# Moving the 8x8 block transform of a convolution layer ahead of its pointwise product

### What does this kernel compute?

```python
# layer 0; x is (4, 64, 256, 256), HID = 170, P = 8
h = einsum('oi,bihw->bohw', w_in, group_norm(x))        # 1x1 product, 64 -> 3 * 170 channels
gate, x_sp, x_fr = split(h, 3, axis=1)
sp = depthwise_conv3x3(x_sp, w_dw)
f = rfft2(x_fr in blocks of 8x8 pixels)                 # forward block transform
fr = irfft2(f * fft_weight)                             # a weight per channel and frequency
x = x + einsum('oi,bihw->bohw', w_out, gelu(gate) * (sp + fr))
# layer 1: scans over rows and columns with matrix products; untouched
```

### What does the change do?

The 1x1 product and the block transform are both linear, one over channels and one over pixels, so their order can be swapped. A pixel-major, block-ordered copy of `x` (`xT`, laid out on the host) is loaded for each tile. TensorE transforms the 64 raw channels in plain fp32 (`forward`, 16 products of 64x64 stationary by 64 columns a tile), ScalarE takes out the coefficients and subtracts the mean from the first one (`coefficients`), and TensorE multiplies by `w_in` (`point`, 16 products of 64x64 stationary by 170 columns a tile, in two steps). The weights product `z` becomes two instructions of 128x680. `xb`, `XF` and their copies go. The freed bank 7 pairs with bank 6, and `wout` moves into bank 4, which it shares with `finv42`.

```diff
-    k["k_Rfwd"] = Rb.T
+    Rt = np.concatenate([R, R], 0).reshape(2, 64, 64).transpose(0, 2, 1).reshape(128, 64).copy()
+    Rt[:, 0] = 1.0 / 64
+    k["k_Rfwd"] = Rt
+    sel[0] = 8.0 * sel[0]
...
-    Rblk, R42, Rfwd = at("Rblk", [128, 64]), at("R42", [128, 128]), at("Rfwd", [128, 128])
-    WP = [at(f"WP{i}", [128, NWP], F32R) for i in range(2)]
+    off_r = base0 + 10496
+    Rblk, R42, Rfwd = at("Rblk", [128, 64]), at("R42", [128, 128]), at("Rfwd", [128, 64])
+    WP = [at(f"WP{i}", [128, W_FR], F32R) for i in range(2)]
+    FR = at("FR", [128, HID])
...
-    xb = [at(f"xb{i}", [128, 1024], F32R) for i in range(2)]
+    off_x = offset[0]
+    xh = [at(f"xh{i}", [128, 4, 2, 64]) for i in range(2)]
+    offset[0] = off_x + 8192
     xr = [at(f"xr{i}", [128, 8, 128], F32R) for i in range(2)]
-    XF = [at(f"XF{i}", [128, 2 * HID]) for i in range(2)]
+    offset[0] += 2752
...
+    XT = [at(f"XT{i}", [128, 512]) for i in range(3)]
+
+    ps = [nc.alloc_psum_tensor(f"ps{i}", [128, 512], F32) for i in range(6)]
+    ps67 = nc.alloc_psum_tensor("ps6", [128, 2, 512], F32)
+    ps += [ps67[:, i, :] for i in range(2)]
...
+    def load_xt(e, b, t):
+        if t >= NT:
+            return
+        if t >= 3:
+            e.wait_ge(sem["fa"], NT * b + t - 2)
+        elif b:
+            e.wait_ge(sem["fa"], NT * b)
+        e.dma_start(XT[t % 3][:], a["xT"][b, t]).then_inc(sem[f"xt{t % 3}"], 16)
+
+    def xt_there(e, b, t):
+        e.wait_ge(sem[f"xt{t % 3}"], 16 * (XTS[t % 3] * b + t // 3 + 1))
...
+            load_xt(e, b, 2 * st + 6)
+            load_xt(e, b, 2 * st + 7)
...
+    def slot(k):
+        p, j = divmod(k, 2)
+        return 4 * (p // 2) + 2 * j + p % 2
+
     def l0_pe(e, b):
         def w(part, c, n):
             return WP[part][:, c:c + n]
 
-        def xs(t, c):
+        def forward(t):
             if t >= NT:
                 return
-            n = 4 * t + c
-            if c == 0:
-                e.wait_ge(sem["xb"], NT * b + t + 1)
-            if n:
-                e.wait_ge(sem["z"], 4 * NT * b + n)
-            for j in range(2):
-                k = 128 * (2 * c + j)
-                for p in range(2):
-                    ins = e.matmul(ps[6][:, HID * j:HID * j + HID], xb[t % 2][:, k:k + 128], w(p, W_FR, HID),
-                                   start=(p == 0), stop=(p == 1))
+            xt_there(e, b, t)
+            if t:
+                e.wait_ge(sem["z"], 2 * (NT * b + t) - (2 if t > 1 else 0))
+            if t == 2:
+                e.wait_ge(sem["xh"], NT * b + 2)
+            for k in range(8):
+                p, j = divmod(k, 2)
+                for i in range(2):
+                    hf = slice(64 * i, 64 * i + 64)
+                    ins = e.matmul(ps[6 + i][64 * j:64 * j + 64, 64 * p:64 * p + 64], XT[t % 3][hf, 64 * k:64 * k + 64],
+                                   Rfwd[hf, :], start=True, stop=True, skip_group_check=True)
+            ins.then_inc(sem["fa"], 1)
+
+        def point(t, h):
+            if t >= NT:
+                return
+            if h:
+                e.wait_ge(sem["z"], 2 * (NT * b + t) + 1)
+            else:
+                e.wait_ge(sem["xh"], NT * b + min(t + 2, NT) if t else NT * b + 1)
+            for p in range(2):
+                for j in range(2):
+                    hf = slice(64 * j, 64 * j + 64)
+                    for i in range(2):
+                        ins = e.matmul(ps[6 + j][64 * i:64 * i + 64, HID * p:HID * p + HID],
+                                       xh[t % 2][hf, 2 * h + p, i, :], FR[hf, :], start=True, stop=True,
+                                       skip_group_check=True)
             ins.then_inc(sem["xs"], 1)
-
-        def fs(t, c):
-            if t >= NT:
-                return
-            n = 4 * t + c
-            e.wait_ge(sem["xf"], 4 * NT * b + n + 1)
-            e.matmul(ps[6][:, 0:2 * HID], Rfwd[:], XF[n % 2][:], start=True, stop=True).then_inc(sem["fs"], 1)
 
         def gate(t, i):
             e.wait_ge(sem["uc"], 3 * (NT * b + t) + i + 1)
...
         def finv(t):
             for k in range(8):
-                if k % 2 == 0:
-                    e.wait_ge(sem["z"], 4 * (NT * b + t) + k // 2 + 1)
+                if k % 4 == 0:
+                    e.wait_ge(sem["z"], 2 * (NT * b + t) + k // 4 + 1)
                 for i in range(2):
                     hf = slice(64 * i, 64 * i + 64)
                     o = ps[2 + i][:].rearrange("p (r k c) -> p r k c", r=8, k=8)[:, :, k, :]
                     for q in (slice(0, 64), slice(64, 128)):
-                        ins = e.matmul(o[q], Z[t % 2][hf, k, q], Rblk[hf, :], start=False, stop=(k == 7))
+                        ins = e.matmul(o[q], Z[t % 2][hf, slot(k), q], Rblk[hf, :], start=False, stop=(k == 7))
                     if k == 7:
                         ins.then_inc(sem["fi"], 1)
 
         def finv42(t):
-            e.wait_ge(sem["z"], 4 * (NT * b + t) + 4)
-            if t:
-                e.wait_ge(sem["ad"], NT * b + t)
+            o42 = ps[4 if t < NT - 1 else 5]
+            e.wait_ge(sem["z"], 2 * (NT * b + t) + 2)
+            if t == NT - 1:
+                e.wait_ge(sem["ge42"], NT * (b + 1))
+            elif t:
+                e.wait_ge(sem["x1"], NT * b + t)
             R = R42[:].rearrange("k (p a i w) -> k p a i w", p=2, a=4, i=2)
             for k in range(8):
                 for p in range(2):
-                    o = ps[4][64 * p:64 * p + HL, :].rearrange("p (a i k w) -> p k a i w", a=4, i=2, k=8)
-                    ins = e.matmul(o[:, k], Z[t % 2][:, k, 128:HID], R[:, p], start=True,
+                    o = o42[64 * p:64 * p + HL, :].rearrange("p (a i k w) -> p k a i w", a=4, i=2, k=8)
+                    ins = e.matmul(o[:, k], Z[t % 2][:, slot(k), 128:HID], R[:, p], start=True,
                                    stop=True, skip_group_check=True)
             ins.then_inc(sem["fi42"], 1)
 
...
+            if t < NT - 1:
+                e.wait_ge(sem["ad"], NT * b + t + 1)
...
-                e.matmul(ps[7][64 * p:64 * p + 64, :], woA, m[:, p], start=True, stop=False, skip_group_check=True)
+                e.matmul(ps[4][64 * p:64 * p + 64, :], woA, m[:, p], start=True, stop=False, skip_group_check=True)
...
         for t in range(NT):
             if t:
                 gate(t, 0)
                 gate(t, 1)
                 conv(t, 0, range(2, 5))
-            xs(t + 1, 0)
+            forward(t + 2)
             if t:
-                conv(t, 1, range(3))
-            fs(t + 1, 0)
-            if t:
-                conv(t, 1, range(3, 5))
+                conv(t, 1, range(5))
             finv(t)
-            xs(t + 1, 1)
+            point(t + 1, 0)
             if t:
                 gate42(t)
-            fs(t + 1, 1)
             pointwise(t + 1, 0)
             pointwise(t + 1, 1)
-            xs(t + 1, 2)
             if t == NT - 1:
                 finv42(t)
             wout(t - 1)
-            fs(t + 1, 2)
             pointwise(t + 1, 2)
             conv(t + 1, 0, range(1))
-            xs(t + 1, 3)
+            point(t + 1, 1)
             if t < NT - 1:
                 finv42(t)
             conv(t + 1, 0, range(1, 2))
-            fs(t + 1, 3)
         wout(NT - 1)
...
-        def xf(t, c):
+        def coefficients(t):
             if t >= NT:
                 return
-            n = 4 * t + c
-            e.wait_ge(sem["xs"], 4 * NT * b + n + 1)
-            if n >= 2:
-                e.wait_ge(sem["fs"], 4 * NT * b + n - 1)
-            e.activation(XF[n % 2][:], ps[6][:, 0:2 * HID], ACT.Copy).then_inc(sem["xf"], 1)
+            e.wait_ge(sem["fa"], NT * b + t + 1)
+            if t >= 2:
+                e.wait_ge(sem["xs"], 2 * (NT * b + t - 1))
+            v = xh[t % 2][:].rearrange("c p i k -> c i p k")
+            u = ps67[:, :, 0:256].rearrange("c i (p k) -> c i p k", p=4)
+            e.activation(v[:, :, :, 1:64], u[:, :, :, 1:64], ACT.Copy)
+            e.activation(v[:, :, :, 0:1], u[:, :, :, 0:1], ACT.Identity, bias=nm).then_inc(sem["xh"], 1)
...
-                for i in range(2):
-                    c = 64 * i + 1 - p
-                    dst = xb[t % 2][hf, :].rearrange("c (k i r w) -> c i r k w", k=8, i=2, r=8)[:, i]
-                    src = P[t % 2][p][hf, 1:9, c:c + 64].rearrange("c r (k w) -> c r k w", w=8).bitcast(F32)
-                    ins = e.activation(dst, src, ACT.Copy)
-            ins.then_inc(sem["xb"], 1)
...
         for t in range(NT):
             ge(t, 0)
             ge(t, 1)
-            xf(t + 1, 0)
             fh42(t - 1)
+            coefficients(t + 2)
             if b and t in (0, 1, 2, 4):
                 for i in (0, 1) if t in (0, 2) else (2, 3):
                     interleave(e, b - 1, NG - 2 + (t >= 2), i)
             if t >= 3 and t % 2:
                 columns((t - 3) // 2)
-            xf(t + 1, 1)
             ge42(t)
             uc(t + 1, 0)
             uc(t + 1, 1)
-            xf(t + 1, 2)
```

(120 more changed lines are left out.)

### What does the profiler show before the change?

The page is one execution under the profiler, slowest core; times in us unless marked ns, Lnnn a source line. Parts: engine busy times, 40 slices in busy tenths (PEclk is TensorE's granted clock), DMA queues, the critical chain, the costliest instruction groups (busy, mean ns, idle before and its releaser), DMA issues.

```text
span 9990.8 us, 185091 instructions
## 1 busy us (share of the span) xinstructions
PE 9274.8 (93%) x71718; PEld 6465.7 (65%) x71718; DVE 8185.9 (82%) x11975; ACT 6225.9 (62%) x10071; POOL 1663.5 (17%) x1824
## 2 busy tenths in 40 slices
PE   1899998999899998998989999899998999989998
PEld 1677765656577775565667777565566777746565
DVE  7788888888688887988868888887986888888786
ACT  0566656566666665556766666655676666665666
POOL 0000002333300000333320000133341000023334
PEclk9999999999999999999999999999999999989999
DMA  3677767575677676658567767756666666674755
GB/s 104 150 147 143 144 126 233 177 244 159 158 150 147 142 144 160 204 173 252 160 152 147 147 142 143 208 166 196 209 181 125 134 131 128 122 240 155 232 175 157
DMA packets 1333108, 1650.89 MB, mean 165 GB/s; under 512 B 845180, under 2 KB 1077260, under 8 KB 1246988
## 3 DMA queue, kind: packets, MB, share of 16 engines
q1 hardware_dynamic: 1332236, 1639.05, 65.1%
HBM read 785.79 MB, written 514.86 MB: 130 GB/s over the span
## 4 chain that ended last, share of the span: by engine, by line
PE 80%; DVE 11%; issue 4%; ACT 3%; DMA 1%; SPq 1%; POOL 0%; DVEq 0%; ACTq 0%; POOLq 0%
PE ps L822 15%; PE ps L1758 14%; PE ps L1771 7%; PE ps L789 6%; PE ps L1782 5%; PE ps L780 5%; PE ps L836 4%; PE ps L1408 3%; PE ps L855 3%; PE ps L880 3%; PE ps L867 3%; PE ps L816 2%; PE ps L883 2%; PE ps L796 2%; DVE S L1542 2%
## 5 line engine op out<-in xcount | busy, mean ns | idle before, releaser
L1151 DVE SCALAR_TENSOR_TENSOR F<-U,LW,F 106x512 f32<-106x512 f32 x2048 | 1536.1, 750 | 54.5
L1758 PE MATMUL ps<-fp,Dwr 128*128 128x512 f32 x6144 | 1549.0, 401 | 1.8 <-DVE tt L1528 1.8
L1758 PEld LDWEIGHTS ps<-fp,Dwr 128*128 128x128 f32 x6144 | 1114.9, 188 | 618.4 <-ACT x L1847 290.5
L1129 DVE TENSOR_TENSOR Z<-ps,LW 128x340 f32<-128x340 f32 x1024 | 522.9, 511 | 745.1 <-PE ps L789 725.5
L1847 ACT ACTIVATE x<-ps,cst 128x512 f32<-128x512 f32 x512 | 351.8, 687 | 1039.9 <-PE ps L1771 1035.6
L822 PE MATMUL ps<-P,WP 128*128 128x512 f32 x3072 | 905.0, 417 | 31.6 <-DMA H<-P 31.6
L822 PE MATMUL ps<-H,WP 128*128 128x512 f32 x3072 | 916.9, 420 | 0.0
L949 ACT ACTIVATE XF<-ps 128x340 f32<-128x340 f32 x1024 | 466.4, 455 | 684.3 <-PE ps L780 683.6
L1771 PE MATMUL ps<-XP,Cwr 128*128 128x512 f32 x3072 | 807.1, 399 | 82.6 <-DVE XP L1893 82.6
L789 PE MATMUL ps<-XF,Rfwd 128*128 128x340 f32 x2048 | 799.2, 472 | 21.0 <-ACT XF L949 20.6
L1069 POOL TENSOR_SCALAR xo<-xo 64x512 f32<-64x512 f32 x4 | 6.0, 1499 | 4839.9 <-DVE xo L1185 4839.9
(11 more groups left out here) (301 smaller groups left out, 19378.7 us busy)
## 6 DMA issues: line engine op xcount, KB each, us to landing
H<-P SPq DMA_DIRECT2D x512, 585.0 KB, 7.2
raw<-x SPq DMA_DIRECT2D x240, 640.0 KB, 11.5
fx_d<-fx SPq DMA_DIRECT2D x112, 1024.0 KB, 6.5
fl_d<-fp SPq DMA_DIRECT2D x112, 1024.0 KB, 6.9
fp<-fl_d SPq DMA_DIRECT2D x112, 1024.0 KB, 6.6
fx<-fx_d SPq DMA_DIRECT2D x112, 1024.0 KB, 5.4
x1h_d<-xo SPq DMA_DIRECT2D x256, 256.0 KB, 9.0
x1v_d<-xo SPq DMA_DIRECT2D x512, 128.0 KB, 8.0
```

What stands on the lines that cost most here:

```text
L1129: e.tensor_tensor(Z[t % 2][:, 2 * c:2 * c + 2, :].rearrange("p a b -> p (a b)"), ps[6][:, 0:2 * HID], Wt, ALU.mult).then_inc(sem["z"], 1)
L1151: ins = e.scalar_tensor_tensor(o, u, wd[0:106, i:i + 1], o, ALU.mult, ALU.add)
L1758: ins = e.matmul(bank(m)[:], Dwr[:, w, c:c + 128], fq[n % 2][x][:, s2, :], start=(s2 == 0 and w == 0 and x == 0), stop=False)
```

### How long did it take before?

| | value |
|---|---|
| median of 3 runs | 9992.77 us |
| span of the profiled execution | 9990.8 us |
| TensorE (PE) busy | 9274.8 us, 93% |
| VectorE (DVE) busy | 8185.9 us, 82% |
| ScalarE (ACT) busy | 6225.9 us, 62% |
| chain that ended last, PE's share | 80% |
| DMA queue q1, share of 16 engines | 65.1% |

### What was predicted before the run?

TensorE alone bounds the first layer at 18.46 us a tile; after the change VectorE is as slow, at 16.2 to 16.6 us. Saving 2.0 us on 256 tiles, 510 us, gives 9,480 us, range 9,400 to 9,600 us.

### Did it help?

The kernel now needs 3.2% less time.

The changed kernel takes 9676.03 us, the median of 4 runs (9668.99 to 9678.73), against 9993.68 us for the kernel before, beside which it was timed: a ratio of 0.9683, with a 95% interval of 0.9669 to 0.9697. It is faster by 318 us, and lies above the predicted range, whose upper end was 9,600 us; the saving is 0.62 of the 510 us that were forecast.

What follows compares the result with a forecast made beforehand.

Steps and rivals of the forecast that it cites:

- That TensorE alone set the pace before: First layer, kernel before: inverse transforms of successive tiles start 18.46 us apart, with TensorE busy 599.92 of 600 us.
- That 64x64 products share the array: Quarter-array fp32 products run some three at once: `forward` costs 0.55 us, `point` 1.1 to 1.5 us a tile.
- The forecast's way to a slower program: 170-column quarter products don't run together: 4.5 and 0.55 us against 4.3 removed; about 10,200 us with bank-4 stall; slower 0.04.
- That TensorE drops to 16.0 or 16.1 us a tile: First layer: removing the products at L780 and L789 and adding quarter products lowers TensorE by about 2.4 us a tile.
- That VectorE would be as slow and set 16.2 to 16.6 us: First layer: two `z` of about 0.85 us leave VectorE 15.5 us; with short inverse-transform waits, 16.2 to 16.6 us a tile.
- That the DMA queue costs some tenths of a microsecond: The queue's 8.37 us of column stores may delay a row load now and then; some tenths of a us allowed.
- That the DMA share would rise towards 0.85: DMA share rises from 0.71 towards 0.85 with the shorter tile and 256 KB more.
- The rival that the added bytes slow the transfers: Follow-up rival: with 256 KB more per tile, `H` lands late whenever issued; 9,640 to 9,680 us; no chance given.

### Why was the prediction too low?

The main cause of the gain is the work taken from TensorE, and the main cause of the shortfall is the order in which one engine issues the DMAs. Both are shown. The queue's engine works through the tiles in pairs, and for each tile it issues a row load: the copy of the normalised rows (`H<-P`) that the 390-column products of TensorE wait for. The program went from 9993.7 to 9676.0 us; with only the odd tile's row load moved ahead of two of the four column stores it took 9467.2 us, 521 us less than the kernel before (9988.6 us beside it). So the shorter TensorE work is worth 521 us and the late row load takes 209 us of it back, 0.8 us a tile over 256 tiles. Those 209 us are two things: 152 us more of waiting for the load on TensorE (155.6 against 3.9 us), and 56 us that the same products took longer (8792.1 us busy against 8735.8), some 29 us of them (an estimate) at a lower granted clock behind 19 of the waits.

**That TensorE alone set the pace before: right.** It was busy for 599.92 of 600 us. With the row load in time it is at 600.00 of 600 again.

**That 64x64 products share the array: right.** The forecast read 32 products of 64 columns in 1.09 us as quarters running together, and estimated 1.1 to 1.5 us for the sixteen 170-column products of a tile. Issued twice, they cost 1.15 us a tile more, 72 ns each, about a quarter of the 285 ns that 170 columns take on the whole array (half of 0.57 us for 340). At their place in the chain they take 0.58 and 0.74 us, 1.3 us a tile. The Trainium skill, page "TensorEngine Tiling (Array Packing)", section "Key Properties", says that different tiles of the array can load weights and multiply in parallel; the 72 ns agree with four at once. The forecast's way to a slower program, where quarters run one after another at 4.5 us a tile, is thereby refuted.

**That TensorE drops to 16.0 or 16.1 us a tile: 0.3 us too little.** The tile is 16.38 us. Removed were 4.3 us; added were 1.32 us and, for the block transform, 0.62 us, which would make 16.1 us. The rest shows at the places where TensorE goes back from quarter to whole-array products, and the forecast had no term for it. First the kernel before, then the one with the row load moved:

```profile
915.00 0.72 PE ps L843 x3
```

```profile
914.22 0.89 PE ps L890 x3
```

In the chain the three products behind a group of `point` take 0.89 us, where the same three took 0.72 us when they stood behind whole-array products; the twelve behind `forward` take 3.04 us instead of 2.90 (2.19 and 0.71). So these two returns cost 0.31 us a tile, 80 us in all. No run took the returns out, so that the switch is their cause is read from the place, not tested. On the way in it is the same: a group of `point` behind the quarter products of the inverse transform takes 0.58 us, one behind whole-array products 0.74 us. The Trainium skill, page "TensorEngine Tiling (Array Packing)", section "Key Properties", says that a change of the tiling mode drains TensorE; the 0.14 to 0.17 us at these places agree with that.

**That VectorE would be as slow and set 16.2 to 16.6 us: wrong as a cause, and near the number by luck.** The weights product took 861 ns, as forecast (0.85 us), and VectorE is busy 15.7 us a tile with the row load in time (575.08 us over 36.6 tiles). But when every 170-column product was issued twice, 1.15 us more a tile for TensorE alone, the whole of it came out in the time, 290 us. VectorE is close, not limiting. The forecast saved 2.0 us a tile, and with the row load in time 521 us over 256 tiles is 2.04 us. That fits because the 0.4 us that the forecast added for VectorE stood in for the 0.3 us that it lacked on TensorE.

**That the DMA queue costs some tenths of a microsecond: this is the step that failed.** The forecast saw the 8.37 us of column stores and allowed some tenths of a microsecond for a row load delayed now and then. The delay cost 0.8 us a tile, the whole of the 209 us. The load was late in nearly every second tile (114 waits in 128 pairs), and TensorE then stood still for 1.3 us on average (22.7 us in 17 waits, 700 to 1300 us) and 1.68 us ahead of 931.58 us. The forecast read the length of the column stores but didn't set the queue engine's whole sequence against the new tile. In the kernel before, the odd tile's row load came 18.4 us after the even one's (905.27 to 923.69 us), just when its data were there (923.66 us, where VectorE's copy of `P` ended); the engine had finished the column stores at 922.50 us, 17.2 us after it began the sequence. Without the two added loads the sequence takes 17.8 us in the new kernel, with them 19.7 us, and 20.2 us in the kernel before. At a tile of 18.46 us that still fits with the landing time: the kernel before with these loads added took 9991.85 us, ratio 1.0001. At 16.38 us it doesn't. The sum is this, from the trace of the changed kernel: the even load is issued at 903.08 us and used from 913.35; one tile of 16.38 us later, at 929.7 us, TensorE wants the odd one, which is issued at 922.82 and lands at 931.5. Issued 1.7 us sooner it would have been in time, which is an estimate of some 18 us for the longest sequence that this tile bears; its data had been ready since 919.4 us. The 17.8 us without the added loads almost fit (3.7 us of waits in 600 us, against 22.7).

**That the DMA share would rise towards 0.85: right, but it isn't what costs.** With the row load moved the share is 0.84, higher than the changed kernel's 0.79, and the time is 209 us less. The rival that the added bytes slow the transfers falls with this: without the added loads the kernel took 9456.4 us, only 11 us less than with them in a better order, though some waits were left in it, and the row loads landed after a median of 7.2 us, against 7.1 us with the added bytes. The Trainium skill, page "DMA: Bandwidth & Descriptors", section "Queues, rings and completion order", says that on each DMA engine descriptors of a queue are consumed in ring order; what is seen here comes ahead of that, on the issuing engine, whose column stores held it for 9.9 us (912.81 to 922.72 us) with the row load behind them. No run here tells how much of that hold is a full queue.

### What carries over to other kernels?

When a tile gets shorter, write down the sequence of the engine that issues the DMAs, with the length of each issue and the moment each one's data are ready, and compare it with the new tile, not the old one: a delay that costs nothing at one pace (ratio 1.0001) costs 209 us at a faster one. A load that someone waits for belongs ahead of stores that nobody waits for yet. An added load has to be placed by who needs it next: the same two loads a few issues too late made the program 5.3% slower than the kernel before.

### What else the runs showed of the hardware

With the two added loads issued behind the odd tile's row load, too late for the tile that needs them, TensorE stood idle for 6.88 us, and afterwards ran at the lower of its two levels. The totals of that kernel for the idle stretch and for the one behind it (the granted clock is the third number from the end):

```profile
914.00:921.00 7.00, 0.24 (x8) 0.24 (x12) 4.96 (x8) 0.05 (x1) 0.00 (x0) 0.71 1.03 250
921.00:927.00 6.00, 6.00 (x44) 4.82 (x41) 0.00 (x0) 0.75 (x2) 0.00 (x0) 0.50 0.70 149
```

At 0.50, which is 1.2 GHz, the block transform took 1.13 us instead of 0.69, and six products of 512 columns 2.93 us instead of 1.70. From the block transform to the end of the twelve 512-column products were 6.35 us instead of 3.58, so this wait cost 2.8 us beyond its own length. That is part of the 845 us that this order lost.

Short waits can do the same. In the changed kernel, where the mean granted clock of 700 to 1300 us is still 0.99, some waits for the row load are followed by slow products:

```profile
8285.32 1.43 PE L882 MATMUL ps<-H,WP 128*106 128x390 f32 x6 [1.93 <-DMA H<-P]
8286.68 1.98 PE L931 MATMUL ps<-F,LW 128*64 128x512 f32 x4
```

The granted clock was 0.50 from 8286.7 to 8289.5 us, and the two products of L931 (four records) took 1.98 us. Behind the wait of 1.68 us that ended at 931.58 us they took 1.08 us, and the granted clock of 932 to 935 us was 1.00. Of the 114 waits of the whole run, 19 were followed by a mean granted clock of 0.66 to 0.77, taken from 1 to 6 us after the products had begun. All 19 were of 1.73 us or more, and ten others as long, up to 2.39 us, were not followed by it. In those stretches TensorE lost some 29 us (an estimate: half of the time at the lower level), about half of the 56 us by which its products took longer; the mean over a long window hides it.

An issue on the DMA queue's engine isn't of a fixed length: the four column stores took 0.61, 3.33, 5.17 and 0.67 us, and whichever load stands behind the even row load takes some 5 us for its two (the load of the raw rows before, 5.04 us; the load of `xT` after, 4.97 us, with the raw rows behind it down to 1.34 us). That is why two more loads lengthened the sequence by about 2 us (17.8 to 19.7 us) and not by 5.
